# Mixture of experts by row blocks of one expert each instead of all experts densely

### What is the reference?

```python
shared = jnp.einsum('ti,hi->th', jax.nn.silu(x @ sh_gate_w.T) * (x @ sh_up_w.T), sh_down_w)
probs = jax.nn.softmax((x @ router_weight.T).astype(jnp.float32), axis=-1)
top_v, top_i = jax.lax.top_k(probs, 2)
top_v = top_v / top_v.sum(axis=-1, keepdims=True)
combine = (jax.nn.one_hot(top_i, 8, dtype=top_v.dtype) * top_v[..., None]).sum(axis=1)
for e in range(8):
    gu = x @ gate_up_proj[e].T
    gate, up = (gu[:, :176], gu[:, 176:])
    cur = jax.nn.silu(gate) * up @ down_proj[e].T
    out = out + cur * combine[:, e:e + 1]
out = out + jax.nn.sigmoid(x @ shared_gate_w.T) * shared
```

### What does the change do?

The router runs for all 16 tiles first. Each token's row is written twice to DRAM by an indirect transfer, into blocks of 128 rows that belong to one expert (at most 39, unused rows are zero; an earlier stage clears them). Meanwhile the shared expert runs densely in 24 steps. Then each of the 39 blocks is loaded, transposed, computed with the weights of its expert, whose number TensorE reads from SBUF into a register, and stored. At the end, two indirect transfers for each tile bring back the results, which VectorE weighs and adds.

```diff
+ROW_TILES = 39
+ZERO_PIECES, ZERO_TILES = 13, 3
...
+                if 0 <= b < ZERO_PIECES:
...
+                    sp.dma_start(rows.rearrange("(t p) d -> p t d", p=P),
+                                 zeros[:].unsqueeze(1).broadcast_to([P, ZERO_TILES, D])).then_inc(shared["zeroed"], 16)
...
         def _(sp):
...
+            def load_rows(i):
+                wait(sp, s["tr_ready"], len(ORDER) + i - 3)
+                sp.dma_start(row_in[i % 4], rows_dram[i * P:(i + 1) * P, :]).then_inc(row_at[i % 4], 16)
+
+            def store_results(i):
+                sp.wait_ge(s["y_out"], i + 1)
+                sp.dma_start(results_dram[i * P:(i + 1) * P, :], row_y[i % 3]).then_inc(y_stored[i % 3], 16)
+
+            sp.wait_ge(s["scattered"], 32 * B)
+            for i in range(4):
+                load_rows(i)
+            for i in range(ROW_TILES):
+                store_results(i)
+                if ready(i + 4):
+                    load_rows(i + 4)
...
         def _(pe):
...
+            def logits(i):
+                wait(pe, s["split_lo"], i + 1)
                 for t in range(TILES):
...
+                    at = 16 * (TILES * ORDER[i] + t)
+                    for k, (x, r) in enumerate(itertools.product((x_hi, x_lo), (router_hi, router_lo))):
+                        for kc in range(2):
+                            last = nc.tensor.matmul(acc[0][:, at:at + EXPERTS + 2], x[i % 2][:, kc, t * S:(t + 1) * S],
+                                                    r[:, kc, :], start=k == 0 and kc == 0, stop=k == 3 and kc == 1)
+                last.then_inc(s["lg_ready"], 1)
...
+            def turn_rows(i):
+                pe.wait_ge(row_at[i % 4], 16 * (i // 4 + 1))
+                wait(pe, s["split_lo"], len(ORDER) + max(i - 1, 0))
+                for kc in range(2):
+                    last = nc.tensor.transpose(misc[i % 2][:, kc * P:(kc + 1) * P], row_in[i % 4][:, kc * P:(kc + 1) * P], ident[:])
+                last.then_inc(s["tr_ready"], 1)
...
+            def row_up(i, which):
+                wait(pe, s["split_lo"], len(ORDER) + i + 1)
+                wait(pe, s["mul_done"], TOTAL + i - 1)
+                for kc in range(2):
+                    hi, lo = (t[i % 2][:, kc * P:(kc + 1) * P] for t in (row_hi, row_lo))
+                    wh, wl = (expert(which, w, kc * 2 * INNER, 2 * INNER) for w in (experts_hi, experts_lo))
+                    out = g_ps[i % 2][:, 0:2 * INNER]
+                    nc.tensor.matmul(out, hi, wh, start=kc == 0, stop=False)
+                    nc.tensor.matmul(out, hi, wl, start=False, stop=False)
+                    last = nc.tensor.matmul(out, lo, wh, start=False, stop=kc == 1)
+                last.then_inc(s["g_ready"], 1)
...
+            def row_down(i, which):
+                wait(pe, s["h_lo"], TOTAL + i + 1)
...
+                wait(pe, s["y_out"], i - 1)
...
+                    out = acc[i % 2][:, 0:D]
...
+            for m in range(TOTAL):
+                up(m)
...
+                if m >= 2:
+                    down(m - 2)
...
+            for i in range(-2, ROW_TILES + 1):
+                if ready(i + 2):
+                    turn_rows(i + 2)
+                if i == -2:
+                    down(TOTAL - 1)
+                if ready(i + 1):
+                    owners[i + 1] = pe.value_load(owner[0:1, i + 1:i + 2], min_val=0, max_val=EXPERTS - 1)
+                    row_up(i + 1, owners[i + 1])
+                if ready(i):
+                    turn_hidden(i)
+                if ready(i - 1):
+                    row_down(i - 1, owners[i - 1])
...
         def _(dve):
...
+            for b in range(B):
+                dve.wait_ge(y_in[b % 2], 32 * (b // 2 + 1))
+                for k in range(2):
+                    wait(dve, s["comb_done"], 2 * b + k)
+                    nc.vector.scalar_tensor_tensor(xres[:, b, :], gathered[b % 2][:, k, :], share[:, k, b:b + 1], xres[:, b, :],
+                                                   ALU.mult, ALU.add).then_inc(s["comb_done"], 1)
...
         def _(act):
...
+            def row_out(i):
+                wait(act, s["down_done"], TOTAL + i + 1)
+                if i >= 3:
+                    act.wait_ge(y_stored[i % 3], 16 * (i // 3))
+                copy(row_y[i % 3], acc[i % 2][:, 0:D]).then_inc(s["y_out"], 1)
...
+            for i in range(-2, ROW_TILES + 1):
+                if ready(i + 2):
+                    row_high(i + 2)
+                if ready(i + 1):
+                    row_silu(i + 1)
+                if ready(i):
+                    turned_high(i)
+                if ready(i - 1):
+                    row_out(i - 1)
+
+        @block.gpsimd
+        def _(pool):
...
+            for b in range(B):
+                for k in range(2):
+                    at = index[:, k * B + b:k * B + b + 1]
+                    pool.indirect_dma_start(rows_dram[:], bass.IndirectOffsetOnAxis(ap=at, axis=0), xn[:, b, :], None).then_inc(s["scattered"], 16)
+            for k in range(3):
+                pool.wait_ge(y_stored[k], 16 * len(range(k, ROW_TILES, 3)))
+            settle()
+            for b in range(B):
+                wait(pool, s["comb_done"], 2 * (b - 1))
+                settle()
+                for k in range(2):
+                    at = index[:, k * B + b:k * B + b + 1]
+                    pool.indirect_dma_start(gathered[b % 2][:, k, :], None, results_dram[:],
+                                            bass.IndirectOffsetOnAxis(ap=at, axis=0)).then_inc(y_in[b % 2], 16)
```

More of the change, by code:

```diff
@@ L604, with mixture @@
 M_STAGES = 4
[L605 to L610, removed]
+SHARED_CHUNKS, INNER, EXPERT_COLS = 6, 176, 1216
+PIECE_COLS, CHUNKS = 6 * P, 19
+EXPERT_BASE = SHARED_CHUNKS * PIECE_COLS
+ROW_TILES = 39
+ZERO_PIECES, ZERO_TILES = 13, 3
+W_COLS = PIECE_COLS
+PAD = 8
+ROUTE = {name: i + 1 for i, name in enumerate("""zero_runs zero_runs_b zero_ends zero_ends_b row_means
+    logits max_logit less_max shared_sign
+    max1 at1 rank1 first1 pick1 without1 max2 at2 rank2 first2 pick2 both
+    weight1 sum1 weight2 sum2 total inverse share1 share2 shared_plus shared_share gated
+    counts run1 run2 run4 run8 blocks blocks_up blocks_down end1 end2 end4
+    starts bases places row1 index1 row2 index2 index
+    passed owner owner_max owner_int""".split())}
+def mixture(nc, mem, shared, weights, router, upper, rank, tile_rank):
     xres, ident, gates, stats = shared["x"], shared["ident"], shared["gates"], shared["stats"]
+    rows_dram, results_dram = shared["rows_dram"], shared["results_dram"]
     def sb(name, shape, dt=F32):
@@ L624, in ps @@
         return mem.enter_context(nc.psum_tensor("m_" + name, [P, cols], F32))
-    stage = [shared["stage"][:, W_COLS * i:W_COLS * (i + 1)] for i in range(M_STAGES)]
+    stage = [shared["stage"][:, PIECE_COLS * i:PIECE_COLS * (i + 1)] for i in range(M_STAGES)]
     staged = shared["mix_staged"]
[L629 to L632, removed]
@@ L649, in mixture @@
[L649 to L655 removed]
+    half_neg = sb("half_neg", [P, B])
+    xn = sb("xn", [P, B, D])
+    x_hi = [sb(f"x_hi{i}", [P, 2, TOK], F32R) for i in range(2)]
@@ new lines, in mixture @@
+    x_lo = [sb(f"x_lo{i}", [P, 2, TOK], F32R) for i in range(2)]
+    e = sb("e", [P, B, EXPERTS + 1])
+    r1 = sb("r1", [P, B])
+    m1 = sb("m1", [P, B, EXPERTS])
+    m2 = sb("m2", [P, B, EXPERTS])
+    both = sb("both", [P, B, EXPERTS])
+    sums = sb("sums", [P, 3, B])
+    share = shared["share"]
+    index_f = sb("index_f", [P, 2, B])
+    index = shared["index"]
+    runs = [sb(f"runs{i}", [P, PAD + B, EXPERTS]) for i in range(2)]
+    ends = [sb(f"ends{i}", [P, PAD + EXPERTS]) for i in range(2)]
@@ new lines, in mixture @@
+    zero_row = sb("zero_row", [1, P], F32R)
+    starts = sb("starts", [P, EXPERTS])
+    passed = sb("passed", [1, 40, EXPERTS])
+    owner_f = sb("owner_f", [1, 40])
+    owner = sb("owner", [1, 40], I32)
+    sg = [sb(f"sg{i}", [P, TOK]) for i in range(2)]
+    h_hi = [sb(f"h_hi{i}", [P, TOK], F32R) for i in range(2)]
+    h_lo = [sb(f"h_lo{i}", [P, TOK], F32R) for i in range(2)]
+    row_in = [xn[:, i, :] for i in range(4)]
+    row_sg = [xn[:, 4 + i, :] for i in range(2)]
+    row_h = [xn[:, 6 + i, :] for i in range(2)]
@@ L657, in mixture @@
+    row_y = [xn[:, 8 + i, :] for i in range(3)]
+    gathered = [xn[:, 11 + 2 * i:13 + 2 * i, :] for i in range(2)]
+    part = lambda buf, k: buf[:].rearrange("p k t -> p (k t)")[:, k * D:(k + 1) * D]
+    row_hi, row_lo = ([part(t[0], i) for i in range(2)] for t in (x_hi, x_lo))
+    turn_hi, turn_lo = ([part(t[0], 2 + i) for i in range(2)] for t in (x_hi, x_lo))
+    misc = [ps(f"misc{i}", TOK) for i in range(2)]
     g_ps = [ps(f"g{i}", TOK) for i in range(2)]
     u_ps = [ps(f"u{i}", TOK) for i in range(2)]
-    c_ps = ps("c", TOK)
@@ L668, in mixture @@
-    last_chunk = CHUNKS - 1
+    names = """in0 pool_set route rstd_done xn_v xn_p tr_ready split_hi split_lo lg_ready exp_done cnt_ready scattered
```

(299 more changed lines are left out.)

411 lines of the change are left out of this document (145 added, 266 removed).

### What does the profiler show before the change?

How to read it: one execution, slowest core, us unless ns; L and a number is a source line. 1 busy time by engine, 2 the same in 40 slices (tenths; PEclk the granted TensorE clock), 3 DMA queues, 4 the chain that set the end, 5 groups by cost and what they waited for, 6 DMA issues and landing times. The chain is left out here.

```text
span 1219.7 us, 20445 instructions
## 1 busy us (share of the span) xinstructions
PE 1073.7 (88%) x6743; PEld 780.8 (64%) x6750; DVE 816.2 (67%) x1469; ACT 572.4 (47%) x1022; POOL 264.2 (22%) x383
## 2 busy tenths in 40 slices
PE   2889999873899999999996599999999999996776
PEld 1555555542666766766774378888888878884454
DVE  5778888815556535545445567788877778875886
ACT  1268878763443232232222444454544454542674
POOL 3112221100000000000000234333433344431771
PEclk9989999985899999999997799999999999999899
DMA  4243343213221000000001200000000000000001
GB/s 135 98 133 123 124 141 120 88 39 96 78 65 52 1 1 1 0 0 0 1 0 39 99 6 5 6 5 4 4 9 4 4 4 4 0 1 1 10 26 35
DMA packets 41585, 47.64 MB, mean 39 GB/s; under 512 B 8577, under 2 KB 34258, under 8 KB 41490
## 3 DMA queue, kind: packets, MB, share of 16 engines
q1 hardware_dynamic: 41522, 46.82, 12.0%
HBM read 27.21 MB, written 6.68 MB: 28 GB/s over the span
## 5 line engine op out<-in xcount | busy, mean ns | idle before, releaser
L485 ACT ACTIVATE a_probs<-a_p 128x512 f32<-128x512 f32 x256 | 140.1, 595 | 57.5 <-PE a_p L293 55.4
L380 DVE TENSOR_REDUCE a_mx<-a_p 128x4 f32<-128x1024 f32 x128 | 153.3, 1219 | 15.3 <-PE a_p L271 15.3
L1600 POOL TENSOR_SCALAR c_ms<-c_ssq 128x4 f32<-128x4 f32 x80 | 16.4, 205 | 612.1 <-DVE c_ssq L1351 612.1
L916 DVE TENSOR_TENSOR m_sg<-m_sg,m_u 128x512 f32<-128x512 f32 x68 | 46.7, 687 | 147.1 <-PE m_u L725 139.3
L1015 ACT ACTIVATE m_sg<-m_g 128x512 f32<-128x512 f32 x68 | 40.7, 599 | 215.1 <-PE m_g L725 214.9
L293 PE MATMUL a_p<-a_stack 32*128 32x256 f32 x512 | 92.9, 332 | 16.4 <-ACT a_probs L485 12.9
L293 PEld LDWEIGHTS a_p<-a_stack 32*128 32x128 f32 x512 | 60.9, 187 | 63.5 <-ACT a_probs L485 43.8
L1497 ACT ACTIVATE c_sq<-c_pj 128x512 f32<-128x512 f32 x80 | 47.8, 598 | 97.9 <-PE c_pj L1194 97.9
L1192 PE MATMUL c_pj<-c_w_hi,c_in_hi 128*128 128x512 f32 x192 | 85.7, 446 | 8.8 <-DVE c_w_lo L1334 7.1
L1264 PE MATMUL c_out<-c_w_hi,c_o_hi 128*128 128x256 f32 x256 | 87.1, 340 | 1.7 <-DVE c_o_lo L1389 1.7
L1603 POOL TENSOR_TENSOR c_rms<-c_ms,c_half_neg 128x4 f32<-128x4 f32 x80 | 81.4, 1018 | 12.2 <-POOL c_ms L1600 0.6
(11 more groups left out here) (246 smaller groups left out, 2675.4 us busy)
## 6 DMA issues: line engine op xcount, KB each, us to landing
a_stack<-a_split SPq DMA_DIRECT2D x48, 256.0 KB
stage<-in_mix_w_dram SPq DMA_DIRECT2D x17, 384.0 KB, 3.0
stage<-in_att_w_dram SPq DMA_DIRECT2D x10, 512.0 KB, 3.9
a_out_dram<-a_heads_out SPq DMA_DIRECT2D x16, 256.0 KB, 2.1
a_bit_f<-in_bit_w_dram SPq DMA_DIRECT2D x12, 256.0 KB, 3.2
x<-in_x_dram SPq DMA_DIRECT2D x4, 512.0 KB, 4.1
a_ctx<-in_ctx_dram SPq DMA_DIRECT2D x4, 512.0 KB, 5.0
a_val<-a_out_dram SPq DMA_DIRECT2D x16, 128.0 KB, 2.8
```

What stands on the lines that cost most here:

```text
L380: nc.vector.tensor_reduce(out, p1[pair][:].rearrange("p (i c s) -> p i c s", i=2, c=2), AX.X, ALU.max, negate=True).then_inc(s["max_done"], 1)
L485: nc.scalar.activation(probs[g % 2][:, j, :, :].rearrange("p c t -> p (c t)"), p2[k % 2][:], ACT.Exp).then_inc(s["exp_done"], 1)
```

### What were the times without the change?

| what | value |
|---|---|
| median of three runs | 1221.02 us (1219.6 to 1227.14) |
| profiled execution's own time, its span | 1221.49 us, 1219.7 us |
| TensorE matmul, weight load busy | 1073.7 us (88%), 780.8 us (64%) |
| VectorE, ScalarE, GpSimd busy | 816.2 us, 572.4 us, 264.2 us |
| mean granted TensorE clock | 0.959 |
| granted clock 280 to 320 us, 420 to 500 us, 660 to 680 us | 0.67, 1.00, 0.61 |
| DMA bytes, mean rate | 47.64 MB, 39 GB/s |

### What happened to the run time?

The kernel now needs 10.3% more time.

The kernel now takes 1346.7 us (median of four runs, 1342.98 to 1350.08), against 1220.31 us before: a ratio of 1.1027 with a 95% interval of 1.0982 to 1.1071. It is slower by some 126 us.

What follows compares the result with a forecast made beforehand. It took the row blocks to be bound by each block's late load, not TensorE; 30 + 122 + 279 + 56 = 487 us against 367 us, 120 us slower: likeliest 1341 us, between 1270 and 1430 (slower: 0.85).

Steps and rivals of the forecast that it cites:

- start to first up-projection: Start of the mixture: routing all 16 blocks before the first matmul costs some 30 us instead of 14.
- shared expert: Mixture, after routing: 24 TensorE steps of little under 5 us each, about 122 us, with scattering hidden behind them.
- 39 row blocks: Mixture, after the shared expert: 39 blocks at 7 us, 273 us, plus some 6 us to fill and drain.
- gathering, to the next stage: End of the mixture: 32 indirect loads stand bare, two blocks in flight, some 3.5 us a block, 56 us.
- mixture: Whole mixture after the change: 487 us, 120 us slower than before.
- mixture before: Whole mixture before the change: from 285.8 to about 652 us, 367 us.
- The bare part: Each row block round: copy of some 0.4 us, issue of 0.34 us and landing of 2.0 us lie bare.
- may add: Row blocks: TensorE, idle half the time, may get a lower granted clock, which adds time; no size given.
- little under 5 us: Shared expert: each step of 12 matmuls of 512 columns and 12 of 256 takes little under 5 us.
- a way in which it could have ended faster: Row blocks and gathering: row loads stay ahead of TensorE, 4 us a block, gathering 40 us: about 1208 us.

### Why was the prediction right?

The forecast was 1341 us and the measured time 1346.7 us. The main cause is the one it named: with the change, each row block after the fourth starts with a wait for its own load, because the load is issued only when an older block has been computed and copied out. That wait is 3.0 us in 35 rounds, 105 us in total. With nothing changed but the order of the two issues, so that the load goes out a round earlier, the wait fell to 6.7 us and the kernel took 1190.98 us, faster than the 1220.31 us before the change.

The second cause lies on top of the first. In the row stage TensorE was granted 0.65 of its full speed on average, a mean of its two levels of 1.2 and 2.4 GHz (the up-projection ran at the lower one in all 35 waiting rounds), and its work on a block took 4.5 us instead of the 3.0 us that it takes at the higher one. When idle matmuls filled part of each wait, the clock went to 0.89, a wait for the load stayed, and the kernel took 1317.56 us: 29 us came back, with 20 of the 35 rounds at the higher level. At 1.5 us a round the clock cost some 52 us in all, an estimate; with the 105 us of waiting that makes 157 us, and the loads a round earlier brought 156 us. The Trainium skill ("TensorE: Matmul & The Clock Gate", HAM oscillation — how this bites in real kernels) says that, where each burst of matmuls is shorter than the wait for DMA behind it, every burst starts again at the half clock; the trace agrees in the effect, with a clock of 0.65, though here the wait of 3.0 us is shorter than the 4.5 us of work.

Term by term, with marks that differ a little: the forecast ended the mixture before at its last matmul, the measured column ends both at the first transfer of the next stage.

| term | predicted | measured |
|---|---|---|
| start to first up-projection | 30 us | 40.0 us |
| shared expert | 122 us | 129.3 us |
| 39 row blocks | 279 us | 273.7 us |
| gathering, to the next stage | 56 us | 53.8 us |
| mixture | 487 us | 496.8 us |
| mixture before | 367 us | 374.2 us (366.9 us to its last matmul) |

The mechanism was right; that the total came within 6 us is in part luck, since two terms that were too small by 10 and 7 us stand beside two that were too large by 5 and 2 us, and some of those were near only because errors within them cancelled.

- A row block was put at 7 us: 3.4 us on TensorE, the copy, an issue, a landing of 2.0 us, and a margin for signals and a register. The 35 waiting rounds took 7.5 us. The bare part (where TensorE does nothing) was about right: 3.0 us, of which 0.41 us from the copy's start to the store, 0.36 us from store to load, 2.2 us from load to transposes, against 2.7 us forecast. TensorE's own part was too small by 1.1 us, at the lowered clock that the forecast had left open as something that "may add", without a price; its margin of some 0.9 us covered most of that. The 35 waiting rounds came to some 18 us more than 7 us each, and the first four blocks, which found their loads done, with filling and draining to some 24 us less. That the term came out near is luck.
- The start was priced too low, by the clock. 128 router matmuls of ten columns each, and transposes between them, fill the last 28 us before the first up-projection, with the clock at 0.55 there (303 to 331 us). The first pairs lie 0.22 us apart; from 305.9 us on it is 0.43 us, although TensorE did not pause.
- The shared expert's steps are shorter than the "little under 5 us" of the forecast: 4.22 us apart late in the stage, so 24 would be 101 us. The stage took 28 us more, since the first steps ran on a lower clock, VectorE held TensorE up once for 3.3 us, and each change of token group stops TensorE for 3.1 us until VectorE has emptied the output banks (9.3 us in three times), in a step of some 11 us. Steps priced too high and group changes not priced nearly cancelled.
- Gathering has the form that was forecast: bare at the end, two blocks in flight. Its price was too high: an indirect load holds GpSimd for 0.95 us and the next starts 1.25 us later, so two make 2.5 us, and every other block waits for VectorE as well, 3.0 us a block instead of 3.5 us: 48 us from the first gather until VectorE has read the last. The 53.8 us come near the forecast of 56 us only with 3.0 us ahead, in which the last results land, and 2.8 us behind.
- The forecast named a way in which it could have ended faster: loads that stay ahead of TensorE, at 4 us a block, and a gathering of 40 us, 1208 us in all. With the loads a round earlier a block took 3.0 us and the kernel 1191 us, with the gathering as long as before. The condition was not met in the change itself.
- That the store ahead of the load in SyncE's queue holds up the load is not the cause: with the load issued before the store, but still after the copy-out, all 35 waits remained at 2.54 us and the kernel took 1322.51 us.

What the change gains is there: TensorE is busy 40 us less in the whole kernel, although part of that time ran at the lower clock; with the loads early it is busy 960.9 us, 113 us less than before, and the mixture takes 345.3 us instead of 374.2 us. Routing all tokens first (40.0 us to the first up-projection instead of 13.8 us) and gathering at the end take back much of it.

### What carries over to other kernels?

Buffers do not make a prefetch; the place of the load in its queue does. Follow the load of block i+4 back to what its queue waits for just before it: here that was the output of block i, which is ready only when TensorE already wants block i+4, so each round paid the whole latency of the load, 3.0 us with copy and issues, with four buffers at hand. When no engine is near full in a stage (TensorE, the busiest, 160 of 274 us here) and the waits on one transfer are nearly as many as the rounds (35 of 39), look for such a ring first, and price the work at the clock that rows show for an engine that stops in each round.

### What did the runs show of the hardware?

- With stops of 3.0 us in each round TensorE's granted clock was 0.65 in the row stage, with stops of 2.54 us 0.75, with stops of 1.3 us 0.89, and nearly without them 0.94. Even at 1.3 us, some 15 of 35 rounds fell back to the lower level. The waits so cost more than their length: taking 105 us of waiting away shortened the stage by 152 us.
- The clock also fell without a stop: it was 0.55 from 303 to 331 us, where router matmuls of ten columns and transposes follow one another without a pause, and pairs of them went from 0.22 to 0.43 us apart.
- Indirect loads of 128 rows of 1 KB took 0.95 us of GpSimd each and landed a median 2.7 us after issue, against 2.2 us for the plain loads of the row blocks, of the same size. The Trainium skill ("DMA: Bandwidth & Descriptors", Anatomy of one DMA — SWDGE (gpsimd) path) gives about 2.0 us fixed for a DMA that GpSimd issues and the bytes at 436 GB/s, which makes 2.3 us for 128 KB, an estimate; the 2.7 us measured here are above it.
- The 32 scatters of 128 KB, 353.7 to 396.4 us, ran wholly under the shared expert, as did the first row loads.
